# Two experts' weights prepared by other engines: low parts of the first on VectorE, staging of the second by SyncE

## The edit

VectorE now subtracts the first expert's low parts (`first_low`), in six pieces of 128x512, one at the end of its instructions for each of batches 1 to 6. SyncE issues the second expert's weights: gate and up when four pieces are done, down when six are. These stand in SyncE's program ahead of the wait for the scatter and of the jobs' loads. GpSimd releases the first expert when the six pieces are done, and splits from the second expert on.

```diff
--- before.py
+++ after.py
@@ -35,6 +35,7 @@
 
 XA_PIECES = 4
 
+FIRST_GU = 4
 FIRST_PARTS = 6
 
 ADD_AFTER = {1: range(0, 4), 2: range(4, 8), 3: range(8, 12), 4: range(12, 16)}
@@ -202,6 +203,7 @@
         s_x = [sem(f"s_x{n}") for n in range(len(GROUPS))]
         s_ident = sem("s_ident"); s_cst = sem("s_cst"); s_wg = sem("s_wg"); s_win = sem("s_win"); s_wout = sem("s_wout"); s_small = sem("s_small"); s_bout = sem("s_bout")
         s_stgu0 = sem("s_stgu0"); s_stdn0 = sem("s_stdn0"); s_stgu = sem("s_stgu"); s_stdn = sem("s_stdn")
+        s_stgu1 = sem("s_stgu1"); s_stdn1 = sem("s_stdn1")
         s_xg = [sem(f"s_xg{n}") for n in range(2)]
         s_lo = [sem(f"s_lo{n}") for n in range(NT)]
         s_hi = [sem(f"s_hi{n}") for n in range(NT)]
@@ -215,7 +217,7 @@
         s_wgs = sem("s_wgs"); s_wgl = sem("s_wgl"); s_wh = sem("s_wh"); s_wl = sem("s_wl")
         s_oh = sem("s_oh"); s_ol = sem("s_ol")
         s_ready = sem("s_ready"); s_lnd = sem("s_lnd"); s_lndb = sem("s_lndb"); s_shift = sem("s_shift")
-        s_wf = sem("s_wf"); s_gsum = sem("s_gsum"); s_gc = sem("s_gc"); s_first = sem("s_first")
+        s_wf = sem("s_wf"); s_gsum = sem("s_gsum"); s_gc = sem("s_gc"); s_first = sem("s_first"); s_first_lo = sem("s_first_lo")
 
         s_ones = sem("s_ones"); s_fill = sem("s_fill"); s_mv = sem("s_mv"); s_std = sem("s_std"); s_nb = sem("s_nb"); s_nb1 = sem("s_nb1")
         s_h = sem("s_h"); s_xn = sem("s_xn"); s_xn_act = sem("s_xn_act"); s_hTp = sem("s_hTp"); s_hTh = sem("s_hTh"); s_hTl = sem("s_hTl")
@@ -301,6 +303,12 @@
                 wait(sp, s_yo, j + 1)
                 sp.dma_start(rows[bass.ds(j * P, P), :], yo[:, u, :]).then_inc(s_yst[u], 16)
 
+
+            sp.wait_ge(s_first_lo, FIRST_GU)
+            sp.dma_start(st_gu[:, :, :], w_gu[:, 1, :, :]).then_inc(s_stgu1, 16)
+            sp.wait_ge(s_first_lo, FIRST_PARTS)
+            sp.dma_start(st_dn, w_dn[:, 1, :, :]).then_inc(s_stdn1, 16)
+
             sp.wait_ge(s_scat, 16 * TOPK * NT)
             for j in range(4):
                 load(j, j % 2)
@@ -368,14 +376,12 @@
                     one = one.rearrange("p (a b) -> p a b", a=1)
                 link(pool.tensor_tensor(out_, in_, one.broadcast_to(shape), ALU.mult))
 
-            def split_part(e, staged, s_first_st, s_st, hi, lo, src):
-                if e == 0:
-
-                    pool.wait_ge(s_first_st, 16)
-                    pool.wait_ge(s_first, FIRST_PARTS)
+            def split_part(e, staged, s_second_st, s_st, hi, lo, src):
+                if e == 1:
+                    pool.wait_ge(s_second_st, 16)
                 else:
-                    pool.wait_ge(s_st, 16 * e)
-                    high(hi[:, e % RW, :, :], staged)
+                    pool.wait_ge(s_st, 16 * (e - 1))
+                high(hi[:, e % RW, :, :], staged)
                 link(pool.tensor_tensor(lo[:, e % RW, :, :], staged, hi[:, e % RW, :, :].bitcast(F32), ALU.subtract))
                 if e + 1 < E:
                     pool.dma_start(staged, src[:, e + 1, :, :]).then_inc(s_st, 16)
@@ -401,12 +407,15 @@
 
                 return pool.value_load(blk_end_i[0:1, e:e + 1], min_val=0, max_val=JOBS)
 
+
+            pool.wait_ge(s_first_lo, FIRST_PARTS)
+            pool.sem_inc(s_ready, 1)
             pool.wait_ge(s_jobs, 1)
-            for e in range(E):
+            for e in range(1, E):
                 if e >= RW:
                     pool.wait_ge(s_down, ended(e - RW) + CREDIT)
-                split_part(e, st_gu[:, :, :], s_stgu0, s_stgu, gu_h, gu_l, w_gu)
-                split_part(e, st_dn, s_stdn0, s_stdn, dn_h, dn_l, w_dn)
+                split_part(e, st_gu[:, :, :], s_stgu1, s_stgu, gu_h, gu_l, w_gu)
+                split_part(e, st_dn, s_stdn1, s_stdn, dn_h, dn_l, w_dn)
                 pool.sem_inc(s_ready, 1)
                 if e in ADD_AFTER:
                     add_input(ADD_AFTER[e])
@@ -1076,6 +1085,17 @@
                 dve.tensor_tensor(wts[:, 0, :], ex[:, :], more, ALU.add)
                 dve.tensor_tensor(wts[:, 1, :], larger, more, ALU.subtract).then_inc(s_wts, 1)
 
+            def first_low(n):
+
+                dve.wait_ge(s_first, n + 1)
+                if n < FIRST_GU:
+                    here = (n // 2, slice((n % 2) * I, (n % 2 + 1) * I))
+                    o, a, h = (v[:, here[0], here[1]] for v in (gu_l[:, 0, :, :], st_gu, gu_h[:, 0, :, :]))
+                else:
+                    here = slice(2 * (n - FIRST_GU), 2 * (n - FIRST_GU) + 2)
+                    o, a, h = dn_l[:, 0, here, :], st_dn[:, here, :], dn_h[:, 0, here, :]
+                dve.tensor_tensor(o, a, h.bitcast(F32), ALU.subtract).then_inc(s_first_lo, 1)
+
             def jobs():
                 link(dve.tensor_copy(blk_end_i[:, :], blk_end[0:1, :]))
                 jt = jobt[:, :].rearrange("p (j e) -> p j e", e=E)
@@ -1100,6 +1120,8 @@
                     weights_ahead()
                 if b == 3:
                     weights()
+                if 0 < b <= FIRST_PARTS:
+                    first_low(b - 1)
                 if b == B - 2:
                     turned(0, 0, bank[1])
```

## The program it belongs to

```python
xn = _layernorm(x)
# attention side
h = _layernorm(xn, ln_w, ln_b)
Q, K, V = split(h @ W_in + b_in, 3);  Q = rope(Q);  K = rope(K)
A = sum(cos_sim(K) * V, axis=-2)
s = (A[:, None, :] * Q) @ W_out + b_out + xn
# experts: 2 of 8 by softmax of xn @ gate_weight.T
for e in range(8):
    gate, up = split(xn @ gu[e].T, 2)
    acc += w[:, e, None] * ((silu(gate) * up) @ dn[e].T)
out = x + s * silu(acc)
```

## Where the time went without the edit

| what | us |
|---|---|
| median of 3 runs (lowest, highest) | 323.68 (321.76, 324.51) |
| the profiled execution | 323.24 |
| its span | 321.4 |
| TensorE busy | 283.6 (88%) |
| VectorE busy | 150.0 (47%) |
| ScalarE busy | 137.4 (43%) |
| GpSimd busy | 209.1 (65%) |
| attention, 74.00 to 88.00: TensorE, VectorE, ScalarE busy | 14.00, 8.74, 8.06 |
| 88.00 to 99.70: TensorE, VectorE, ScalarE busy | 10.26, 6.89, 7.52 |
| GpSimd, low parts of 128x2048 and 128x1024, mean of one | 4.598, 2.407 |
| VectorE, 128x512 subtraction from PSUM (L1115), mean of one | 0.692 |

### Profiler output for the unedited kernel

How to read it: one execution, slowest core, us unless ns; L and a number is a source line. 1 busy time by engine, 2 the same in 40 slices (tenths; PEclk the granted TensorE clock), 3 DMA queues, 4 the chain that set the end, 5 groups by cost and what they waited for, 6 DMA issues and landing times.

```text
span 321.4 us, 6487 instructions
## 1 busy us (share of the span) xinstructions
PE 283.6 (88%) x1736; PEld 246.6 (77%) x1737; DVE 150.0 (47%) x359; ACT 137.4 (43%) x324; POOL 209.1 (65%) x169
## 2 busy tenths in 40 slices
PE   8898969999998999999999999999999999996000
PEld 8464858898996788989889889889889898885000
DVE  2777964766662333333333433432432333332992
ACT  3866224565455343343343343343343333433830
POOL 1980057777367993994999987916916906777741
PEclk9999987999997999999999999999999999999755
DMA  6999012223206361271171552551551234544561
GB/s 195 352 384 374 18 51 106 107 100 109 90 0 214 84 212 49 56 245 48 59 242 52 185 134 106 195 181 48 191 185 49 65 114 118 160 130 130 168 179 65
DMA packets 27679, 44.58 MB, mean 139 GB/s; under 512 B 3345, under 2 KB 22673, under 8 KB 26642
## 3 DMA queue, kind: packets, MB, share of 16 engines
q1 hardware_dynamic: 22002, 22.92, 21.8%
q0 software_dynamic: 5664, 21.50, 21.2%
HBM read 27.89 MB, written 16.52 MB: 138 GB/s over the span
## 4 chain that ended last, share of the span: by engine, by line
PE 73%; DVE 13%; ACT 5%; issue 3%; POOL 2%; DMA 1%; SPq 0%; DVEq 0%; ACTq 0%; POOLq 0%
PE bank L806 35%; PE bank L826 17%; PE bank L737 7%; PE bank L815 5%; PE bank L777 3%; PE bank L768 2%; DVE xn L1135 2%; DVE xn L1141 2%; PE bank L750 1%; POOL gu_l L379 1%; DMA xs<-in_x 1%; DVE bns L895 1%; PE bank L674 1%; PE bank L756 1%; ACT xn L629 1%
## 5 line engine op out<-in xcount | busy, mean ns | idle before, releaser
L806 PE MATMUL bank<-gu_h,parts_j 128*128 x312 | 102.6, 411 | 0.5 <-POOLq L410 0.5
L806 PEld LDWEIGHTS bank<-gu_h,parts_j 128*128 128x128 f32 x312 | 56.5, 191 | 11.7 <-issue 0.8
L806 PE MATMUL bank<-gu_l,parts_j 128*128 x156 | 62.2, 399 | 0.0
L1115 DVE TENSOR_TENSOR parts_j<-bank,parts_j 128x512 fp32r<-128x512 f32 x39 | 27.0, 692 | 69.7 <-ACT parts_j L601 69.7
L826 PE MATMUL bank<-dn_h,parts_j 128*128 x312 | 57.3, 281 | 1.6 <-DVE parts_j L1115 1.6
L826 PEld LDWEIGHTS bank<-dn_h,parts_j 128*128 128x128 f32 x312 | 50.8, 189 | 5.3 <-issue 1.8
L1110 DVE TENSOR_TENSOR work_j<-bank,work_j 128x512 f32<-128x512 f32 x39 | 27.0, 692 | 54.8 <-PE bank L806 54.8
L606 ACT ACTIVATE work_j<-bank 128x256 f32<-128x256 f32 x39 | 15.0, 384 | 87.3 <-PE bank L826 87.3
L358 POOL DMA_INDIRECT rows<-xn,slots_i x32 | 31.0, 968 | 29.8 <-DVE slots_i L1056 20.4
L369 POOL TENSOR_TENSOR gu_h<-st_gu,ones 128x2048 fp32r<-128x2048 f32 x7 | 25.2, 3595 | 32.6 <-PE bank L826 31.2
L826 PE MATMUL bank<-dn_l,parts_j 128*128 x156 | 44.2, 284 | 0.0
(11 more groups left out here) (147 smaller groups left out, 453.5 us busy)
## 6 DMA issues: line engine op xcount, KB each, us to landing
st_gu<-in_w_gu POOLq DMA_DIRECT2D x7, 1024.0 KB, 5.2
rows<-parts_j SPq DMA_DIRECT2D x1, 4992.0 KB, 21.4
work_j<-rows SPq DMA_DIRECT2D x39, 128.0 KB, 2.2
rows<-work_j SPq DMA_DIRECT2D x39, 128.0 KB, 1.7
work_j<-in_w_dn POOLq DMA_DIRECT2D x7, 512.0 KB, 4.2
work_a<-in_x POOLq DMA_DIRECT2D x4, 512.0 KB, 5.0
result<-xn SPq DMA_DIRECT2D x7, 256.0 KB, 2.4
xs<-in_x SPq DMA_DIRECT2D x3, 512.0 KB, 7.1
```

The costliest lines, as they stand in the source:

```text
L806: ins = pe.matmul(bank[2 * up + u][:, :], a[:, u, k, :], c, start=(n == 0), stop=(n == 3 * KD - 1))
L1115: dve.tensor_tensor(dT_l[:, u, :, :], bank[4][:, :], dT_h[:, u, :, :].bitcast(F32), ALU.subtract).then_inc(s_dT, 1)
```

## Expected

TensorE, busy nearly without a break, bounds the jobs; late rows start the first job at 104.8, 5.1 us later, plus 0.4 us of low clock: 323.7 + 5.5 = 329.2 us, range 326.6 to 331.6.

## Timing with the edit

The kernel now needs 1.7% more time.

The changed kernel takes 328.88 us (median of 4 runs, 327.49 to 329.71) against 323.37 us in the same comparison. The ratio is 1.017, with a 95% interval of 1.0112 to 1.0227: some 5.5 us slower. The profiled execution took 327.49 us (span 325.7).

The account below looks back on a forecast made before the run.

Parts of the forecast that it names:

- SyncE's wait: Before the first job, SyncE's rows load stands behind the wait for VectorE's sixth piece: 97.42 + 0.17 + 0.6 = 98.2 us.
- The landing behind the weights: First job's rows, queued on SyncE behind 512 KB of down weights, land 4.5 us after issue, at 102.7.
- The low clock: TensorE's long idle time before the first job may lower its clock for a little longer: 0.4 us more.
- Nothing gives it back: After the first job's late start nothing recovers the loss, as TensorE bounds the jobs.
- The way to end not slower: Rows don't queue behind the weights, land after 2.2 us at 100.5; job starts at 102.5; 325.8 us; within 1% 0.12.
- VectorE's pieces are free: In the attention, six 128x512 pieces of at most 0.69 us each hide in VectorE's waits of about a microsecond.
- The 0.54 us to win: Before the first job TensorE waits 0.54 us for GpSimd's release; all that taking subtraction off GpSimd can return.

## Looking back

### Why the prediction was right, and where a step missed

The forecast was 329.2 us, and 328.88 us were measured. The main cause is the one forecast. SyncE works in order, so the first job's rows could be loaded only once VectorE's sixth low piece was done and the second expert's 512 KB of down weights had been issued: at 97.13 us instead of 84.86. TensorE needs these rows ahead of the last batch's mixing, and stood idle for 5.79 us. With the first two loads of rows moved ahead of that wait, to 86.54 us, and everything else of the change kept, the kernel took 321.09 us, a ratio of 1.001 (0.9949 to 1.0071) to the kernel before. The other way round, the kernel before with nothing but a wait that holds the rows back to 96.70 us took 326.71 us, a ratio of 1.0136. The sum came out 0.3 us from the measured time partly by luck, as two of its terms missed in opposite directions.

- **SyncE's wait, right.** The forecast put the release at 98.2 us; it came at about 96.7, in a trace whose earlier stages ran 1.5 us ahead. With the rows late but ahead of the weights the ratio was 1.0114 (3.7 us). The difference to 1.017, 1.8 us, falls to the weights in front; it is not clear of the noise of the times, but in the traces the rows land 1.5 us later and TensorE idles 2.0 us longer with the weights in front.
- **The landing behind the weights, sized too long.** 4.5 us were expected and 3.5 to 3.6 measured; 2.0 us without the weights ahead. That they delay the rows was right. The reason given, that a transfer waits behind a large one of SyncE's own queue, was too narrow: in the kernel before with the added wait, a 1 MB load of GpSimd's, issued 1.5 us earlier, made the rows take 4.0 to 4.1 us. The Trainium skill, page "DMA: Bandwidth & Descriptors", section "Issuing engines are not separate DMA queues", says that transfers started by the scalar, sync or GpSimd engine end up on the same 16 DMA engines and interleave there. The traces of this case agree: 4.0 us beside GpSimd's load against 2.0 us with no large load ahead.
- **The low clock, too small.** After the idle time the turning and mixing ran at the lower level, 1.2 GHz (granted clock 0.50 from 99 to 107 us), and kept TensorE busy for 3.12 us where the trace of before has 1.74: 1.4 us more, and 0.24 us more in the first job's gate and up matmuls (4.80 against 4.56). The forecast had 0.4 us for all of this. From the end of the output projection ahead of the turning to the end of those matmuls the step grew from 7.8 to 13.7 us, by 5.9 us. Of these 4.3 us are idle time: 5.79 us, less the 0.94 us ahead of the mixing and the 0.54 us ahead of the first job that the kernel before has and the changed one has not. The other 1.6 us are TensorE's longer work, and nearly all of it is the clock; some 0.2 us are the turning, which no longer overlaps the matmuls ahead of it (0.22 us before; 0.41 us after a pause in the kernel with the rows ahead of the weights). This and the shorter landing nearly cancel in the sum. The split is that of two traces: in two other kernels whose rows came in time the first job's matmuls met the full clock, and the same step took 6.3 us.
- **Nothing gives it back, right.** From the end of the first job's gate and up matmuls to the end of the last down matmuls both traces take 191.6 us.
- **The way to end not slower, mis-added.** It was that the rows do not queue behind the weights, for 325.8 us. Its own steps, the job at 102.5 instead of 99.74 us, add up to 326.5; the 0.7 us taken off for a low clock that passes in the idle time stand on no row. The kernel with the rows late but ahead of the weights is that case. It took 326.23 us, a ratio of 1.0114, and its first job's gate and up matmuls still took 4.96 us, nearly all at the lower level: the idle time had not used that up.
- **VectorE's pieces are free, right.** They took 0.67 to 0.69 us each and lay in its wait of about a microsecond for the next projection; from 74 to 88 us TensorE was busy for 14.00 of 14.00 us before and after. With VectorE's pieces alone and the staging left to GpSimd the kernel took 322.46 us, ratio 0.9993 (0.9957 to 1.0028).
- **The 0.54 us to win, wrong.** The row of before named GpSimd's release as what ended TensorE's idle 0.54 us ahead of the first job. With the release made earlier (by 97.83 us with the rows' loads moved ahead, where the mixing ends at 98.60, and by 98.24 with the loads left to GpSimd), TensorE still stood for 0.56 us there, now put down to "issue". GpSimd's release had only coincided with another delay between the mixing and the job. TensorE's program reads the job's expert into a register there, but whether this is the delay was not tried by itself. It is no fixed cost: in the three kernels whose rows came late, with the mixing at the lower clock level, there is no gap ahead of the job. So relief of GpSimd had nothing to give: its busy time fell from 209.1 to 202.1 us, and no wait of TensorE's hung on it.

### What to carry to other kernels

An engine that only issues transfers is still a program in order: before a new wait and a new load are put into it, look at what stands behind them and when its consumer needs it. Here moving up the first two loads of rows, with the wait for the scatter, made the change neutral. A wait that a profile puts down to an engine for half a microsecond is proof of neither cause nor gain until the release is made earlier and the idle time goes.

### What the runs showed of the hardware that was not expected

GpSimd's scatter instructions grew when they started while VectorE was subtracting from SBUF to SBUF. In the changed kernel they take 0.96 us each, but these, which started 0.03 to 0.30 us after VectorE's pieces at 68.54, 75.13 and 81.98 us, took 1.32, 1.21 and 1.47 us. The first piece, at 61.55 us, came 0.39 us after a scatter had started, and that one kept its 0.96 us (timelines of VectorE and GpSimd):

```profile
61.55 0.69 DVE L1097 TENSOR_TENSOR gu_l<-st_gu,gu_h 128x512 fp32r<-128x512 f32 x1
68.54 0.69 DVE L1097 TENSOR_TENSOR gu_l<-st_gu,gu_h 128x512 fp32r<-128x512 f32 x1
...
61.16 0.96 POOL L366 DMA_INDIRECT rows<-xn,slots_i  x1 [0.30 <-issue]
...
67.48 0.96 POOL L366 DMA_INDIRECT rows<-xn,slots_i  x1 [0.30 <-issue]
68.75 1.32 POOL L366 DMA_INDIRECT rows<-xn,slots_i  x1 [0.30 <-issue]
70.37 0.96 POOL L366 DMA_INDIRECT rows<-xn,slots_i  x1 [0.30 <-issue]
...
75.43 1.21 POOL L366 DMA_INDIRECT rows<-xn,slots_i  x1 [0.30 <-issue]
...
82.01 1.47 POOL L366 DMA_INDIRECT rows<-xn,slots_i  x1 [0.31 <-issue]
```

Each of the three grew by the time that the piece still had to run, less some 0.12 us (68.54 + 0.69 - 68.75 = 0.48, and 0.36 us of growth). Two scatters in the kernel with the rows' loads moved ahead do the same (0.61 and 0.43 us left, 0.49 and 0.31 us of growth). Where a scatter had clearly started first, by 0.28 us or more, it kept its 0.96 us and the piece its 0.67 to 0.69. Within 0.04 us of each other it went either way: the scatter at 82.01 grew, but in three other traces the scatter kept its 0.96 us and the piece took 0.73 to 0.76.

The Trainium skill, page "GPSIMD Engine Reference", section "Specifications", has GpSimd's SBUF interfaces shared with VectorE, with contention where a VectorE instruction has two SBUF inputs; each piece has two, and the lengthened scatters above agree. The mean of a scatter rose from 968 to 1003 ns, 1.1 us over the 32, and nothing waited for it here. That the shared interface is the reason was not tried.

Also, on the chip of the experiments the kernel before took from 317.85 to 323.50 us, with mean granted clocks from 0.963 in the shortest run to 0.947 in the longest. The first job's gate and up matmuls took 4.56 us in one trace and 3.06 us in two kernels that issue the same TensorE work, and so a gain of half a microsecond at that place could not have been read from the medians alone.
